# A convolution kernel on eight cores: one matmul for a channel's top rows, and its matrices made by f32r matmuls

## The edit

The two `top` matmuls become one. Its weights are the patch columns of both halves of the channel and 32 zero columns (96 in all), and the matrices' 96 columns are streamed; the product of half s with its own matrix is taken from the block (s, s) of the result, the rest is not read. The top rows are gated and stored every 4 channels instead of every 16, from two alternating banks, and their layout in DRAM is transposed.

`make` uses f32r matmuls. The features, now 99, stand in two groups, each in the partitions 0.. and again in 64..; the basis has its high part in the first and its low part in the second, so that one matmul adds both. It is run with the features' high part and with their low part. The last six pieces of 48 need both groups, the others one: 54 blocks for a chunk. GpSimd copies each block to f32r, in the space of `y_low`, ahead of the matmuls. The features' high and low parts are made in the first stage, where the ring of `xs` has 7 slots instead of 8.

```diff
-KFEAT = 112
+KFEAT = 99
+GROUP_P, GROUP_Q = range(0, 63), range(63, KFEAT)
...
+SINGLE = PIECES - NTOP // 2 // PIECE
+BLOCKS = SINGLE + 2 * (PIECES - SINGLE)
...
-    X_RING, P_RING = 8, 4
+    X_RING, P_RING = 7, 4
...
+                if n == 8:
+                    for h in range(2):
+                        v.wait_ge(feat_high, h + 1)
+                        v.tensor_tensor(keep["feat"][1][:, h].rearrange("p t s -> p s t"), ps[:, FEAT + h, 0:2 * HID].rearrange("p (s t) -> p s t", s=2),
+                                        keep["feat"][0][:, h].bitcast(F32).rearrange("p t s -> p s t"), ALU.subtract).then_inc(feat_low, 1)
...
-                    pe.matmul(ps[0:KFEAT, FEAT, 0:HID], sel3[:], q3[:, 0], start=True, stop=True)
-                    for k in range(3):
-                        pe.matmul(ps[0:KFEAT, FEAT, HID:2 * HID], sel5[:, k], q5[:, 0, k], start=(k == 0), stop=(k == 2))
-
-                    for ct in range(CT):
-                        ins = pe.matmul(ps[:, FILT, ct * F64:(ct + 1) * F64], filt[:, ct * 128:(ct + 1) * 128], mix[:], start=True, stop=True)
+                    for h in range(2):
+                        pe.matmul(ps[:, FEAT + h, 0:HID], sel3[:, h], q3[:, 0], start=True, stop=True)
+                        for k in range(3):
+                            pe.matmul(ps[:, FEAT + h, HID:2 * HID], sel5[:, k, h], q5[:, 0, k], start=(k == 0), stop=(k == 2))
+
+                    for ct, (bank, at) in enumerate(FILT_AT):
+                        ins = pe.matmul(ps[:, bank, at:at + F64], filt[:, ct * 128:(ct + 1) * 128], mix[:], start=True, stop=True)
                     ins.then_inc(feat_ps, 1)
...
-                    act.copy(keep["feat"][:, :, 0], ps[0:KFEAT, FEAT, 0:HID])
-                    act.copy(keep["feat"][:, :, 1], ps[0:KFEAT, FEAT, HID:2 * HID])
-                    act.copy(keep["filt"][:].rearrange("p c f -> p (c f)"), ps[:, FILT, 0:CT * F64]).then_inc(feat_sb, 1)
+                    for h in range(2):
+                        act.copy(keep["feat"][0][:, h].rearrange("p t s -> p s t"),
+                                 ps[:, FEAT + h, 0:2 * HID].rearrange("p (s t) -> p s t", s=2)).then_inc(feat_high, 1)
+                    for ct, (bank, at) in enumerate(FILT_AT):
+                        ins = act.copy(keep["filt"][:, ct], ps[:, bank, at:at + F64])
+                    ins.then_inc(feat_sb, 1)
...
+    C_RING = 2 * L_RING
...
-    TOPS = 16
+    TOPS = 4
...
-        basis = shared[0:KFEAT].rearrange("p (n c f) -> p n c f", c=PIECE, f=128)
+        basis = shared[:].rearrange("p (n c f) -> p n c f", c=PIECE, f=128)
         gt = shared[:, 0:G_RING * TILES].rearrange("p (n a) -> p n a", a=TILES)
-        TOP_AT, SIDE_AT = G_RING * TILES, G_RING * TILES + TOPS * NM
-        gt_top = shared[0:NTOP, TOP_AT:SIDE_AT].rearrange("p (t m) -> p t m", m=NM)
+        TOP_AT, SIDE_AT = G_RING * TILES, G_RING * TILES + 2 * TOPS * NTOP
+        gt_top = shared[NM:2 * NM, TOP_AT:SIDE_AT].rearrange("p (n t c) -> p n t c", n=2, c=NTOP)
         d_side = shared[:, SIDE_AT:SIDE_AT + SMALL_RING * 4 * NT].rearrange("p (n s b r) -> p n s b r", s=2, b=2, r=NT)
+        cast = y_low[:].rearrange("p n s (h c f) -> p (n s h) c f", c=PIECE, f=128)
+        basis_cast = sem("basis_cast")
...
+        def user(n):
+
+            chunk, k = divmod(n, BLOCKS)
+            return chunk * PIECES + min(k, SINGLE + (k - SINGLE) // 2)
...
+        def top_part(t, s):
+
+            return view(ps[s * NM:(s + 1) * NM, TOP + t // TOPS % 2], s * NTOP, [[2 * NTOP, TOPS], [1, NTOP]])
...
-                    sp.dma_start(dram(scratch["g"], (t - TOPS + 1) * GROW + 128 * KEPT, [[NM, NTOP], [GROW, TOPS], [1, NM]]),
-                                  gt_top).then_inc(top_out, 16)
+                    sp.dma_start(dram(scratch["g"], (t - TOPS + 1) * GROW + 128 * KEPT, [[NTOP, NM], [GROW, TOPS], [1, NTOP]]),
+                                 gt_top[:, t // TOPS % 2]).then_inc(top_out, 16)
...
-                wait(sp, made_ps, n - B_RING + 1)
-                sp.dma_start(basis[:, n % B_RING], io["basis"][n % PIECES]).then_inc(basis_in[n % B_RING], 16)
+                        wait(sp, g_out[k], 32 * (n // BLOCKS * CHUNK // G_RING))
+                    wait(sp, top_out, 16 * (n // BLOCKS * CHUNK // TOPS))
+
+                wait(sp, basis_cast, n - B_RING + 1)
+                sp.dma_start(basis[:, n % B_RING], io["basis"][n % BLOCKS]).then_inc(basis_in[n % B_RING], 16)
...
-                pe.wait_ge(basis_in[n % B_RING], 16 * (n // B_RING + 1))
-
                 wait(pe, made[n % 2], (n - MAKE_RING) // 2 + 1)
-                chunk = n // PIECES
-                for c in range(PIECE):
-                    ins = pe.matmul(view(ps[:], n % MAKE_RING * 1024 + c * 256, [[1, 2 * CHUNK]]), basis[:, n % B_RING, c],
-                                    keep["feat"][:, chunk * CHUNK:(chunk + 1) * CHUNK].rearrange("p t s -> p (t s)"), start=True, stop=True)
+                chunk, k = divmod(n, PIECES)
+                groups = (0, 1) if k >= SINGLE else (1,) if NROW <= k * PIECE < NROW + NSIDE else (0,)
+                block = chunk * BLOCKS + k + max(0, k - SINGLE)
+                for h in groups:
+                    pe.wait_ge(basis_cast, block + 1)
+                    for c in range(PIECE):
+                        for part in range(2):
+
+                            first, last = h == groups[0] and part == 0 and c % 2 == 0, h == groups[-1] and part == 1
+                            ins = pe.matmul(view(ps[:], n % MAKE_RING * 1024 + c * 256, [[1, 2 * CHUNK]]), cast[:, block % C_RING, c],
+                                            keep["feat"][part][:, h, chunk * CHUNK:(chunk + 1) * CHUNK].rearrange("p t s -> p (t s)"),
+                                            start=first, stop=last, skip_group_check=True)
+                    block += 1
...
-            def top(t, s):
-                at, slot = t % TOPS * NM, 2 * (t % CHUNK) + s
-                return pe.matmul(ps[0:2 * NTOP, TOP[s], at:at + NM], m_tops[:, slot:slot + 2], d_top[:, t % SMALL_RING, s], start=True, stop=True)
+            def top(t):
+                at, slot = t % TOPS * 2 * NTOP, 2 * (t % CHUNK)
+
+                return pe.matmul(ps[0:3 * NM, TOP + t // TOPS % 2, at:at + 2 * NTOP], d_top[:, t % SMALL_RING].rearrange("p s m -> p (s m)"),
+                                 m_top[:, slot:slot + 2].rearrange("p s c -> p (s c)"), start=True, stop=True)
...
-                wait(pe, top_gated, t // TOPS)
-                top(t, 0)
-                top(t, 1).then_inc(top_done, 1)
+                wait(pe, top_gated, t // TOPS - 1)
+                top(t).then_inc(top_done, 1)
...
-                    wait(act, top_out, 16 * (t // TOPS))
-                    act.activation(gt_top.rearrange("p t m -> p (t m)"), ps[0:NTOP, TOP[0]], AF.Gelu).then_inc(top_gelu, 1)
+                    wait(act, top_out, 16 * (t // TOPS - 1))
+                    act.activation(gt_top[:, t // TOPS % 2], top_part(t, 0), AF.Gelu).then_inc(top_gelu, 1)
...
-                    v.scalar_tensor_tensor(gt_top.rearrange("p t m -> p (t m)"), ps[0:NTOP, TOP[1]], 0.0,
-                                           gt_top.rearrange("p t m -> p (t m)"), ALU.max, ALU.mult).then_inc(top_gated, 1)
+                    v.scalar_tensor_tensor(gt_top[:, t // TOPS % 2], top_part(t, 1), 0.0, gt_top[:, t // TOPS % 2],
+                                           ALU.max, ALU.mult).then_inc(top_gated, 1)
...
+                    v.wait_ge(made_ps, (t // CHUNK + 1) * PIECES)
...
-            pool.memset(m_tops[:, 2 * CHUNK], 0.0).then_inc(clear, 1)
+            pool.memset(d_top[:, :, 2], 0.0).then_inc(clear, 1)
...
+                    wait(pool, prod[1], t)
+                    for n in range(t // CHUNK * BLOCKS, (t // CHUNK + 1) * BLOCKS):
+                        pool.wait_ge(basis_in[n % B_RING], 16 * (n // B_RING + 1))
+
+                        wait(pool, made_ps, user(n - C_RING) + 1)
+                        pool.tensor_copy(cast[:, n % C_RING], basis[:, n % B_RING]).then_inc(basis_cast, 1)
...
-                pool.tensor_copy(d_top[0:64, k], own[0:64, :, 0:NR * (NM - 1) + 1:NR])
+                pool.tensor_copy(d_top[0:64, k, 0:2], own[0:64, :, 0:NR * (NM - 1) + 1:NR])
                 first = lambda m: NR * m - 1
-                pool.tensor_copy(d_top[64:128, k, :, 0:NM // 2], own[64:128, :, first(NM // 2):first(NM):NR])
-                pool.tensor_copy(d_top[64:128, k, :, NM // 2:NM - 1], own[64:128, :, first(1):first(NM // 2):NR])
-                pool.tensor_copy(d_top[64:128, k, :, NM - 1:NM], own[0:64, :, 0:1]).then_inc(small_in, 1)
+                pool.tensor_copy(d_top[64:128, k, 0:2, 0:NM // 2], own[64:128, :, first(NM // 2):first(NM):NR])
+                pool.tensor_copy(d_top[64:128, k, 0:2, NM // 2:NM - 1], own[64:128, :, first(1):first(NM // 2):NR])
+                pool.tensor_copy(d_top[64:128, k, 0:2, NM - 1:NM], own[0:64, :, 0:1]).then_inc(small_in, 1)
...
```

(81 more changed lines are left out.)

## What the kernel has to compute

```python
x = gn(x)                                   # groups of 3 channels, x is (4, 96, 256, 256)
x = einsum('oc,bchw->bohw', w_in, x)        # 96 -> 384 channels
xf = rfft2(8x8 patches of x) * fft_filt     # a filter per channel and frequency
x = irfft2(xf)
x12 = dwconv3x3(x, w_dw)
x1_3 = relu(dwconv3x3(x12[:, :192], w_dw3))
x2_5 = relu(dwconv5x5(x12[:, 192:], w_dw5))
x = gelu(x1_3) * x2_5                       # 192 channels
out = x_in + einsum('oc,bchw->bohw', w_out, x)
```

## Where the time went without the edit

| | |
|---|---|
| median of 3 runs | 1188.95 us (1187.25 to 1190.99) |
| the profiled execution, and its span | 1186.65 us, 1185.1 us |
| TensorE busy in the span | 1035.3 us (87%) |
| VectorE, ScalarE, GpSimd busy | 649.0, 567.1, 448.7 us |
| first `make` matmul, last of all `make` matmuls | 301.4 us, 726.9 us |
| the two `make` phases, busy TensorE | 132.9 us |
| GpSimd copy of 128x128 f32 (`side_pad`) | 0.30 us mean |
| issue to landing: basis block of 224 KB, y of 271.8 KB | 2.8 us, 4.6 us |

### One profiled run, no edit

One profiled execution on the slowest core, in us unless ns is written; L12 is line 12 of the kernel. 1 busy time (PEld: TensorE's weight loads), 2 busy tenths in 40 slices (PEclk: granted clock), 3 DMA queues, 4 the chain that ended last, 5 costly groups with the idle time before them and its releaser, 6 DMA issues. The chain is left out here.

```text
span 1185.1 us, 25921 instructions; the slowest of 8 cores (1175.5 to 1185.1 us)
## 1 busy us (share of the span) xinstructions
PE 1035.3 (87%) x7744; PEld 933.2 (79%) x7744; DVE 649.0 (55%) x826; ACT 567.1 (48%) x778; POOL 448.7 (38%) x1064
## 2 busy tenths in 40 slices
PE   4585799996597999999999797999999998788877
PEld 4585699996497999999999797999999997222222
DVE  3376677664134577776776234677677775122222
ACT  3274466663233455555555132555555553433332
POOL 0000000000101788888887002888888885000000
PEclk9698799999699999999999898999999999798998
DMA  9994499999763999999999564999999994999997
GB/s 236 250 275 127 142 336 345 338 326 326 178 173 117 226 247 258 247 236 273 253 252 249 152 175 119 242 253 248 250 255 257 253 248 126 296 325 319 302 312 226
DMA packets 130198, 289.42 MB, mean 244 GB/s; under 512 B 26709, under 2 KB 51882, under 8 KB 130048
## 3 DMA queue, kind: packets, MB, share of 16 engines
q1 hardware_dynamic: 122896, 262.79, 79.9%
q10 hardware_dynamic: 7168, 24.97, 7.0%
HBM read 194.70 MB, written 93.00 MB: 243 GB/s over the span
## 5 line engine op out<-in xcount | busy, mean ns | idle before, releaser
L522 PE MATMUL psC<-y_high,mat_high 128*128 128x256 f32 x1152 | 342.9, 298 | 10.6 <-POOL d_top L658 10.6
L522 PE MATMUL psC<-y_high,mat_low 128*128 128x256 f32 x1152 | 326.5, 283 | 0.0
L522 PE MATMUL psC<-y_low,mat_high 128*128 128x256 f32 x1152 | 326.1, 283 | 0.0
L603 DVE TENSOR_TENSOR y_low<-d,y_high 128x1024 fp32r<-128x1024 f32 x192 | 239.8, 1250 | 97.2 <-ACT y_high L565 97.0
L522 PEld LDWEIGHTS psC<-y_high,mat_high 128*128 128x128 f32 x1152 | 220.1, 191 | 11.2 <-issue 11.1
L522 PEld LDWEIGHTS psC<-y_high,mat_low 128*128 128x128 f32 x1152 | 219.9, 191 | 0.0
L522 PEld LDWEIGHTS psC<-y_low,mat_high 128*128 128x128 f32 x1152 | 219.1, 190 | 0.0
L565 ACT CAST y_high<-d 128x1024 fp32r<-128x1024 f32 x192 | 200.1, 1042 | 0.1
L577 ACT ACTIVATE shared<-psC 128x272 f32<-128x272 f32 x192 | 76.4, 398 | 240.6 <-PE psC L530 235.8
L716 PE MATMUL psD<-g,w_out 96*96 96x512 f32 x268 | 137.1, 666 | 42.7 <-ACT g L697 38.2
L510 PE MATMUL psC<-feat,shared 112*128 112x192 f32 x768 | 132.9, 337 | 31.7 <-DMA shared<-in_basis 31.6
(11 more groups left out here) (88 smaller groups left out, 1460.4 us busy)
## 6 DMA issues: line engine op xcount, KB each, us to landing
d<-y_d SPq DMA_DIRECT2D x384, 271.8 KB, 4.6
y_d<-y SPq DMA_DIRECT2D x64, 544.0 KB, 5.7
g<-g_d SPq DMA_DIRECT2D x33, 768.0 KB, 19.0
shared<-in_basis SPq DMA_DIRECT2D x96, 224.0 KB, 2.8
g_d<-shared SPq DMA_DIRECT2D x192, 104.0 KB
y_d<-y SPq DMA_DIRECT2D x64, 272.0 KB, 5.3
xp<-in_x_patches SPq DMA_DIRECT2D x17, 768.0 KB, 14.3
xr<-in_x_tiles SPq DMA_DIRECT2D x33, 384.0 KB, 16.0
```

The lines of the kernel that those rows point to most:

```text
L522: pe.matmul(out[:, j * NT:(j + NJ - 1) * NT], mat[mk][:, t // 2 % 2, start:start + 128], parts[yk][:, q % 2 * (NJ - 1) * NT:(q % 2 + 1) * ...
L603: v.tensor_tensor(split(y_low, t % L_RING), own_patches(t), split(y_high, t % H_RING).bitcast(F32), ALU.subtract).then_inc(low_set, 1)
```

## Measured

Run time went down by 1.5%.

The changed kernel takes 1169.51 us (1167.23 to 1172.32, four runs) against 1189.97 us, a ratio of 0.985 with a 95% interval of 0.983 to 0.988: some 20 us faster, where 39 us were forecast. The spans of the two profiled executions are 1185.1 and 1166.0 us.

A forecast was written before the change was run, and what follows sets the result against it. The prediction took TensorE to bound the convolution stage. From 1189 us it took 19 for the channel loop and 22 for the two make phases and added 2 for the first stage: 1150 us, range 1120 to 1200.

The forecast's parts named there:

- The cost of the top rows in the forecast: Channel loop: two top records instead of four, each keeping 0.085 us, save 0.17 us per channel, 33 us over 192.
- The loop's share of the gain: Channel loop: with DMA engines 98% and GpSimd 84% busy, only 0.10 us per channel is counted, 19 us in all.
- The matmuls of make: Make phases: eight f32r matmuls of 192 columns need 0.75 to 0.95 us per block, against 1.30 us per piece.
- feared case: Make phases: f32r matmuls at fp32's pace, 140 us per phase instead of 62, kernel near 1320 us; chance of slower 0.18.
- The feed of make: Make phases: casts 0.7 to 0.9 us, loads about 1 us; 54 blocks at 0.95 us save 11 us per phase.
- The cost ahead of make: First stage: more small feature matmuls and copies add 2 us.

## Review

### Why the forecast of 1150 us was wrong by half its gain

**The main cause.** The change makes TensorE's work per channel 0.24 us shorter (2.77 to 2.53 us), but GpSimd, which gathers the small operands, can't follow. Its copies of 0.18 to 0.24 us stretch to over a microsecond when VectorE's subtraction of 1.23 us runs, and every third or fourth channel TensorE waits for the last of them. The mean period fell only from 2.78 to 2.71 us in the first chunk of 96 channels and 2.73 us in the second, and the loop gave 11 us of a possible 44 to 46. In the trace of the changed kernel 52 of TensorE's starts into a next channel are late by more than a quarter of a microsecond; each comes 0.25 to 0.42 us after the end of GpSimd's last copy, and the waits at this place add up to 33 us. The changed kernel took 1169.51 us; with half of the subtraction left out it took 1146.31 us, with two of GpSimd's copies left out 1144.07 us, and with half of the loads left out 1170.99 us. So it is GpSimd behind VectorE, and neither the DMA engines nor VectorE's own chain. With the top rows' change alone the kernel took 1180.47 us, and its loop had the same long periods. That both engines meet at a shared port was not measured as such; what the trace shows is that 189 of 191 subtractions had a copy that started inside them and ended 0.04 to 0.15 us after them. The Trainium skill, SBUF — State Buffer, section "Who interferes with whom", states that a VectorE instruction with two SBUF inputs contends with a GpSimd instruction that reads SBUF, that the port pair they share is an exclusive lock, and that the order of issue decides which of the two blocks. The trace agrees for a GpSimd instruction that comes second: a copy of two elements per partition that started 0.03 us after the subtraction ended 0.04 us after it, and took 1.24 us instead of 0.18 us.

**The cost of the top rows in the forecast: right.** The forecast said that two records instead of four would save 0.17 us per channel; they did (0.34 to 0.17 us). The tile matmuls also came closer, from about 0.119 to 0.115 us; why is open.

**The loop's share of the gain: wrong.** Of the 33 us that the records save, the forecast counted 19 us, 0.10 us per channel, and kept the rest back for engines said to be nearly full (DMA 98%, GpSimd 84%). The loop gave 11 us. The limit was real but lay wholly with GpSimd and was much tighter: the mean period fell by 0.07 us in the first chunk and 0.05 us in the second. A share of 84% looked like room for a period of 2.3 us (84 us of work for 36 channels in 100 us). It was none: much of the rest were short waits between GpSimd's own dependent copies, and GpSimd hardly ever waited for TensorE. In 100 us of the loop before the change its longest waits were for itself (engine and tile that waited, for what; us in total, times, longest):

```profile
POOL shared L650 <- POOL d_top L658: 4.3, 17, 0.3
POOL side_pad L645 <- POOL d_top L658: 3.7, 18, 0.5
...
POOL shared L650 <- PE psC L535: 0.9, 1, 0.9
```

GpSimd writes these operands into three slots in turn. An engine that never waits for its user to free a slot has no lead over it.

**The matmuls of make: right.** The forecast had 0.75 to 0.95 us for the eight f32r matmuls of a block; they take 0.90 us. Its feared case, f32r matmuls of 192 columns at fp32's pace, did not come: one takes 0.112 us, as much as one of 256 columns (0.115 us), so here the streamed columns don't set the pace. The Trainium skill, TensorE: Matmul & The Clock Gate, section "LDWEIGHTS (loading the stationary operand)", gives the loading of P weight columns as P/1.2 ns; an estimate by it is 107 ns for 128 columns. In the trace one weight load starts every 112 ns, near that, though the record of a single one lasts 192 ns.

**The feed of make: wrong.** The forecast took 0.95 us per block of the basis and 11 us of gain per phase, 22 in all. It had named a bandwidth of 252 GB/s as well, but a block of 256 KB takes 1.04 us at that, more than the 0.95 us it used, and it had no term for the latency of a load. The block took 1.33 us in the first phase and 1.16 us in the second, and both phases gave 8 us on the slowest core (11 us by the medians of the eight cores). GpSimd's cast, forecast at 0.7 to 0.9 us from an assumed 1 ns per column that no measurement showed, takes 0.61 us and was not the limit; the latency of the ring was. A slot is free when its block is cast, and the next block needs 3.7 us to land: with the cast and the hand-overs about 4.6 us, over four slots 1.16 us. In the first phase four blocks that were issued just behind the first loads of y took 12 us to land; TensorE waited up to 9.7 us for them. With a fifth slot the kernel took 1159.85 us and a block 1.02 us. The landing rose by 0.3 us with it, which suggests that bandwidth plays a part too; this was not tested by itself. Before the change most of this was hidden behind matmuls of 1.30 us per piece: once the matmuls had begun, TensorE waited 11 us for blocks in the first phase and under 1 us in the second, and fp32 pieces needed 48 blocks instead of 54.

**The cost ahead of make: right in size, by luck.** The forecast added 2 us for extra matmuls and copies in the first stage. By the medians of the eight cores the first make matmul came 1.7 us later (296.6 instead of 294.9 us), but the last matmul of the mixing stage ended at the same time (282.0 and 282.1 us). The delay lies behind it, where the first block is larger and is cast (0.61 us) ahead of the first make matmul; how the rest is made up is open.

### What to carry to other kernels

Before a term is taken off the busiest engine, look at whether each engine that feeds it ever waits for it: one that waits only for itself, as GpSimd did here at a busy share of 84%, may already be at the pace of the loop. Copies of GpSimd that run beside VectorE's two-input instructions are to be priced by how often they meet one, not by their shortest duration. For a ring of loads, compare the work per slot with the round trip (landing plus use) divided by the slots, and not with the bandwidth alone.

### What the runs showed of the hardware

- A GpSimd copy of two elements per partition took 0.18 us alone and 1.24 us when it started just after a VectorE subtraction of 1.23 us with both inputs in SBUF; with subtractions of 0.69 us GpSimd's busy time for the same copies fell from 84 to 59 us per 100 us. The subtraction took 1.23 us in the median whether it began during a copy or not.
- f32r matmuls with 128 weight columns came every 0.112 us with 192 streamed columns and every 0.115 to 0.12 us with 256.
- With five loads of 256 KB under way instead of four, a block landed after 4.0 instead of 3.7 us, and one came every 1.02 instead of 1.16 us.
- An fp32 matmul with 96 weight columns took 0.17 us in the stream both with 32 and with 96 streamed columns: the old kernel's two took 0.34 us, the new one 0.17 us.
- DMA engines that show 96% of busy time need not be the limit: with half of the loaded bytes left out they showed 56% and the kernel took the same time.
